# A graph network's first loads: U in one transfer, identity and first stripe ahead of the constants

### Which function is being tuned?

```python
def layer_0(x, W, U, w_scale):
    Ws = 0.5 * (W + jnp.swapaxes(W, -1, -2))
    A = jax.nn.sigmoid(U @ U.T)                  # U is 2048 x 16
    K = Ws * A[None, :, :]
    d = jax.lax.rsqrt(jnp.maximum(K.sum(axis=-1), 1e-12))
    K = K * d[:, :, None] * d[:, None, :]
    return w_scale * jnp.einsum('bnm,bmc->bnc', K, x)

x = _layernorm(x + layer_0(x, adj, U, w_scale))
x = _layernorm(x + layer_1(x, adj, mask, W0, b0, W1, b1, W2, b2, Wout, bout))   # three aggregations over adj
x = _layernorm(x + layer_2(x, adj, weight, bias))                               # adj.T @ (x W)
x = _layernorm(x + layer_3(x, adj, mask, weight, bias, gamma, beta))            # adj @ x, normalised over all graphs
```

### Which lines change?

U comes as one transfer that reads its 16 rows eight times, instead of eight transfers. SyncE asks for the identity (with a semaphore of its own), the first stripe of graph 0 and its features in front of the other constants. ScalarE waits for the identity alone; VectorE waits for the constants, and subtracts on w0s, behind the second stripe. Graph 0's loads stand outside SyncE's loop, which begins at graph 1.

```diff
--- before.py
+++ after.py
@@ -124,6 +124,7 @@
 
 
         u_in = sem("u_in")
+        eye_in = sem("eye_in")
         consts_in = sem("consts_in")
         const_made = sem("const_made")
         b0_in = sem("b0_in")
@@ -289,7 +290,7 @@
 
             return ht[:, :] if s else row_ring[:, :, :].rearrange("p q w -> p (q w)")
 
-        N_CONSTS = 5 + 8 + 2 + 5 + 1 + 1
+        N_CONSTS = 4 + 8 + 2 + 5 + 1 + 1
         W0_STEP = 8
         U_STEPS = W0_STEP + 3 * 4 + 3
 
@@ -368,7 +369,21 @@
                                 sp.wait_ge(row_used[k], n - 1 + OPEN)
                         row_half(b, i, s, q // 2)
 
-            for dst, src in ((ident, ident_in), (w1s, w1), (w2s, w2), (wouts, wout), (mask, mask_in)):
+            def first_loads(b):
+
+                for q in range(Q):
+                    col_block(b, 0, q)
+                    if q % 2 == 0:
+                        row_half(b, 0, 0, q // 2)
+
+            def features(b):
+
+                sp.dma_start(x0[:, :], x_in[bass.ds(b, 1), :, :].rearrange("a p n -> p (a n)")).then_inc(x_in_done, 16)
+
+            sp.dma_start(ident[:, :], ident_in).then_inc(eye_in, 16)
+            first_loads(0)
+            features(0)
+            for dst, src in ((w1s, w1), (w2s, w2), (wouts, wout), (mask, mask_in)):
                 sp.dma_start(dst[:, :], src).then_inc(consts_in, 16)
             for h in range(2):
                 sp.dma_start(w0s[h * C:(h + 1) * C, :], w0).then_inc(consts_in, 16)
@@ -381,15 +396,8 @@
                 sp.dma_start(cbias[:, n, :], v.partition_broadcast(P)).then_inc(consts_in, 16)
             sp.dma_start(wsc[:, :], wscale.partition_broadcast(P)).then_inc(consts_in, 16)
             sp.dma_start(w0row, w0[C - 1, :].partition_broadcast(P)).then_inc(consts_in, 16)
-            with sp.Fori(0, B) as b:
-
-                sp.wait_ge(l2_used, b * T - 2 + OPEN_L2)
-                sp.wait_ge(y_out, (b + 1) * 16)
-                sp.dma_start(x0[:, :], x_in[bass.ds(b, 1), :, :].rearrange("a p n -> p (a n)")).then_inc(x_in_done, 16)
-                for q in range(Q):
-                    col_block(b, 0, q)
-                    if q % 2 == 0:
-                        row_half(b, 0, 0, q // 2)
+            def graph_loads(b):
+
                 sp.wait_ge(proj, b * 2 * EPI + OPEN)
                 sp.wait_ge(u_step, W0_STEP - 1)
                 blocks(b, 1, 1, rows_wait=False)
@@ -413,6 +421,14 @@
                     else:
                         sp.wait_ge(l2_used, b * T + L2_BEFORE[i] + 1 + OPEN_L2)
                     l2_load(b, i)
+
+            graph_loads(0)
+            with sp.Fori(1, B) as b:
+                sp.wait_ge(y_out, (b + 1) * 16)
+                sp.wait_ge(l2_used, b * T - 2 + OPEN_L2)
+                features(b)
+                first_loads(b)
+                graph_loads(b)
 
             sp.wait_ge(y_out, 16 * (B + 1))
             sp.wait_ge(x3_out, 16 * (B + 1))
@@ -961,12 +977,11 @@
             act.sem_inc(y_out, 32)
 
             act.dma_start(pick[:, :], pick_in).then_inc(u_in, 16)
-            for g in range(P // R):
-                act.dma_start(ht[g * R:(g + 1) * R, :], ut).then_inc(u_in, 16)
+            act.dma_start(ht[:, :], ut.unsqueeze(0).broadcast_to([P // R, R, N])).then_inc(u_in, 16)
             for lr in range(2):
                 act.wait_ge(u_step, 4 + lr)
                 nc.scalar.activation(rounded[lr], k_slot[:, lr, :], ACT.Copy).then_inc(u_rounded, 1)
-            act.wait_ge(consts_in, N_CONSTS * 16)
+            act.wait_ge(eye_in, 16)
             nc.scalar.activation(ident16[:, :], ident[:, :], ACT.Copy).then_inc(const_made, 1)
             head(0, 0, 0)
             pair_of_stripes(0, 0, True)
@@ -1223,6 +1238,9 @@
             def layers_0_to_2(b, with_stats=False):
                 for s in range(2):
                     stripe(b, 0, s, first=True, start=(s == 0))
+                if type(b) is int and b == 0:
+                    dve.wait_ge(consts_in, N_CONSTS * 16)
+                    u_next(nc.vector.tensor_tensor(w0s[:, :], w0s[:, :], w0row, ALU.subtract))
                 mean_x(b)
                 with dve.Fori(1, TP) as jj:
                     for s in range(2):
@@ -1273,7 +1291,7 @@
             start_at_one(dve, *row_used, *at_lo, k_done[1], k_done[3], x_lo, y_bias)
             u_next(nc.vector.memset(ones[:, :], 1.0))
             u_next(nc.vector.memset(half_neg[:, :], -0.5))
-            dve.wait_ge(u_in, (1 + P // R) * 16)
+            dve.wait_ge(u_in, 2 * 16)
 
             h1 = xs[:, :, :].rearrange("p t c -> p (t c)").bitcast(BF16)
             u_next(nc.vector.tensor_copy(h1, ht[:, :]))
@@ -1284,10 +1302,6 @@
                 dve.wait_ge(u_rounded, lr + 1)
                 u_next(nc.vector.scalar_tensor_tensor(dst[:, :], rounded[lr], pick[:, 2 * lr + 1:2 * lr + 2],
                                                       k_slot[:, lr, :], ALU.mult, ALU.add))
-            dve.wait_ge(consts_in, N_CONSTS * 16)
-
-
-            u_next(nc.vector.tensor_tensor(w0s[:, :], w0s[:, :], w0row, ALU.subtract))
 
             layers_0_to_2(0)
             with dve.Fori(1, B) as b:
```

### Where does the old version spend its time?

The page is one execution under the profiler, slowest core; times in us unless marked ns, Lnnn a source line. Parts: engine busy times, 40 slices in busy tenths (PEclk is TensorE's granted clock), DMA queues, the critical chain, the costliest instruction groups (busy, mean ns, idle before and its releaser), DMA issues.

```text
span 2395.3 us, 42402 instructions
## 1 busy us (share of the span) xinstructions
PE 2213.9 (92%) x13122; PEld 1037.9 (43%) x13122; DVE 1263.8 (53%) x2597; ACT 986.3 (41%) x2089; POOL 591.8 (25%) x588
## 2 busy tenths in 40 slices
PE   4889999998999989999899989999899998999986
PEld 2344444443445434454444534444344543445354
DVE  7951189323982159721795119832398115962147
ACT  5831078202761047510683117711376104741036
POOL 2420044201441024300342004420144102430014
PEclk9999999999999999999999999999999999999998
DMA  8930689017960389415891179802795038931531
GB/s 231 315 109 18 245 273 288 30 67 272 297 225 27 115 285 304 140 44 197 271 303 56 44 266 295 266 27 73 275 302 193 30 137 279 309 115 44 211 141 71
DMA packets 337741, 430.59 MB, mean 180 GB/s; under 512 B 17234, under 2 KB 280404, under 8 KB 323156
## 3 DMA queue, kind: packets, MB, share of 16 engines
q1 hardware_dynamic: 335056, 419.79, 52.9%
q10 hardware_dynamic: 2564, 8.92, 1.2%
HBM read 416.58 MB, written 12.06 MB: 179 GB/s over the span
## 4 chain that ended last, share of the span: by engine, by line
PE 75%; DVE 8%; DMA 7%; issue 5%; ACT 3%; POOL 1%; ACTq 0%; SPq 0%; POOLq 0%; DVEq 0%
PE acc L548 13%; PE side L440 10%; PE acc L503 9%; PE acc L504 9%; PE acc L505 9%; PE acc L451 8%; PE acc L566 6%; DMA col_ring<-adj 4%; PE side L443 3%; DMA ht<-adj 3%; PE side L493 2%; DVE at L1025 1%; PE side L473 1%; PE side L458 1%; ACT gate L801 1%
## 5 line engine op out<-in xcount | busy, mean ns | idle before, releaser
L1415 POOL TENSOR_TENSOR pair<-pair,gate 128x512 f32<-128x512 f32 x256 | 325.9, 1273 | 627.0 <-DVE pair L1024 599.1
L440 PE MATMUL side<-ident,col_ring 128*128 128x128 f32 x2048 | 341.0, 290 | 101.5 <-DVE at L1025 38.3
L548 PE MATMUL acc<-at,xs 128*64 128x512 f16 x3072 | 390.5, 394 | 27.2 <-DVE xs L1133 24.2
L440 PEld LDWEIGHTS side<-ident,col_ring 128*128 128x128 f32 x2048 | 219.5, 143 | 394.7 <-issue 216.8
L798 ACT ACTIVATE at<-side 128x512 f32 (+1 forms) x512 | 305.9, 597 | 202.4 <-PE side L440 173.4
L503 PE MATMUL acc<-at,pair 128*128 128x512 f16 (+1 forms) x1024 | 388.4, 379 | 0.0
L504 PE MATMUL acc<-at,pair 128*128 128x512 f16 (+1 forms) x1024 | 388.1, 379 | 0.0
L505 PE MATMUL acc<-at,pair 128*128 128x512 f16 (+1 forms) x1024 | 388.1, 379 | 0.0
L1025 DVE TENSOR_TENSOR at<-side,at 128x512 f32 (+1 forms) x512 | 350.0, 684 | 0.0
L801 ACT ACTIVATE gate<-side 128x512 f32<-128x512 f32 x512 | 305.0, 596 | 0.1
L451 PE MATMUL acc<-pair,v 128*64 128x512 f32 x1024 | 273.3, 618 | 6.0 <-POOL v L1428 6.0
(11 more groups left out here) (172 smaller groups left out, 2162.9 us busy)
## 6 DMA issues: line engine op xcount, KB each, us to landing
col_ring<-adj SPq DMA_DIRECT2D x512, 256.0 KB, 5.0
row_ring<-adj SPq DMA_DIRECT2D x128, 512.0 KB, 5.6
ht<-adj SPq DMA_DIRECT2D x128, 512.0 KB, 5.6
pair<-adj SPq DMA_DIRECT2D x40, 1024.0 KB, 7.3
row_ring<-adj SPq DMA_DIRECT2D x32, 1024.0 KB, 5.2
col_ring<-adj SPq DMA_DIRECT2D x24, 1024.0 KB, 6.7
ht<-adj SPq DMA_DIRECT2D x16, 1024.0 KB, 6.0
xs<-adj SPq DMA_DIRECT2D x16, 512.0 KB, 5.0
```

What stands on the lines that cost most here:

```text
L440: mm = nc.tensor.transpose(turn[:, q % 2, t * P:(t + 1) * P], col_ring[:, q, t, :], ident[:, :])
L548: mm = nc.tensor.matmul(acc[g * C:(g + 1) * C, home, :], xs[:, i, part_ * C:(part_ + 1) * C], at[:, h, i, c:c + W], start=(first and n == ...
L1415: nc.gpsimd.tensor_tensor(k, k, gate[:, 0, :], ALU.mult).then_inc(k_done[q], 1)
```

### How fast was the old version?

| | before |
|---|---|
| median of 3 runs | 2398.12 us (2396.8 to 2398.85) |
| profiled execution, time / span | 2397.07 us / 2395.3 us |
| TensorE matmul busy | 2213.9 us (92%) |
| VectorE busy | 1263.8 us (53%) |
| ScalarE busy | 986.3 us (41%) |
| GpSimd busy | 591.8 us (25%) |
| HBM, over the span | 179 GB/s |

### What happened to the run time?

About level: a run takes 0.2% more time than it did.

| | before | changed |
|---|---|---|
| median | 2394.66 us, 22 runs (2387.47 to 2399.71) | 2399.27 us, 22 runs (2392.92 to 2407.14) |
| ratio to before, 95% interval | | 1.002 (1.0011 to 1.0029) |
| profiled execution, time / span | 2397.07 / 2395.3 us | 2397.98 / 2396.2 us |
| TensorE's first transpose starts | 24.56 us | 30.15 us |

Single executions of one kernel differ by 12 to 14 us in this table, and the three runs first given for the kernel before (2398.12) lie in the upper half of its spread; the 22 runs are what the change is measured against. The change made the kernel slower, by 2.6 to 6.9 us, where the forecast had it 3.4 us faster.

What follows compares the result with a forecast made beforehand. U's landing was taken to bound the start: 3.7 us gained by landing it near 10 us, less 0.3 us for the moved subtraction, gives 3.4 us, so 2394.7 us, range 2391.3 to 2398.3.

Steps and rivals of the forecast that it cites:

- U bounds the start: At the start, U's eight copies are the last transfers VectorE waits for, landing at 13.73 us.
- unchanged chain of 10.83 us: From U's landing, VectorE's cast, two subtractions and two roundings run without a gap to TensorE's first transpose at 24.56 us.
- the start's shift is carried on: Work behind the start has no clock of its own, so an earlier start ends the kernel earlier by about as much.
- the moved subtraction: VectorE's subtraction on w0s, 0.29 us, goes behind the second stripe, before the mean; counted as 0.3 us lost, at most 1.2.
- the landing of U "near 10": U, begun near 3 us and needing 5.7 us plus about a microsecond to be noticed, lands near 10, gaining 3.7 us.
- the forecast's 183: U's assumed rate in GB/s beside first stripe and features: half of 366, an estimate, so 5.7 us for 1 MB.
- the constants for what slowed U before: While U flew, full DMA engines carried only 119 GB/s because the small constants went beside it.
- U at the full rate: Better case at the start: U lands near 8 us and the gain passes 0.2%.
- The way named for a slower kernel: 2.5 MB go ahead of U, which lands at 14; 1.2 us lost at second stripe: 2399.6 us; slower had chance 0.04.

### Why was the prediction wrong?

The forecast was 3.4 us faster; measured were 4.6 us slower (2399.27 against 2394.66 us).

**The main cause.** U came 5.59 us later, at 19.32 us instead of 13.73, and TensorE's first transpose with it. It came later because it was asked for in one transfer with the eight copies in its outermost dimension, beside the first stripe and the features, which had been put in front of the constants: its first packet went at 5.4 us instead of 2.7, and then it moved at 82 GB/s instead of 111. What each part does shows in the combinations (start of the cast that waits for U, in us):

| | constants first | first stripe and features first |
|---|---|---|
| U in eight transfers | 13.73 | 15.87 |
| U in one transfer, copies outermost | 14.83 | 19.32 |
| U in one transfer, rows outermost | not run | 13.23 |

The form alone costs 1.10 us, the order alone 2.14; together 5.59, so 2.35 us of it exists only where both meet. The same transfer with its 16 rows in the outer dimension, in the new order, takes 6.09 us off and brings the kernel back to the time of before: ratio 0.9997 (0.9984 to 1.0010), where the change has 1.002 (1.0011 to 1.0029).

**The transfer has half the engines.** When the other loads were held back until U had landed, the engines' mean share was 0.49 and 0.52 in two stretches of 4 us, at 115 GB/s. The Trainium skill (DMA: Bandwidth & Descriptors, Rules for kernel authors) names this: an outermost dimension of c copies, c under 16, confines a transfer to at most c engines. The trace agrees with it in the share, a half for c = 8, and in that 16 rows outermost raised the share of U's queue to 58.3%; no view tells the engines apart. The packet records of the traces agree too: with the copies outermost U has eight packets in flight and hardly ever more, in the other forms up to 16 or 17.

**Half the engines is not shown to be what made it slow.** U's flight, from its 8 KB packets in the records of the six traces:

| U, and what flies beside it | first packet, us | last packet's end, us | GB/s between | mean packets in flight |
|---|---|---|---|---|
| eight transfers, constants (before) | 2.7 | 12.2 | 111 | 13.0 |
| copies outermost, constants | 3.2 | 13.6 | 100 | 7.6 |
| copies outermost, nothing | 3.1 | 12.9 | 107 | 8.0 |
| eight transfers, stripe and features | 3.3 | 14.9 | 90 | 7.2 |
| copies outermost, stripe and features (changed) | 5.4 | 18.2 | 82 | 7.2 |
| rows outermost, stripe and features | 5.5 | 12.0 | 163 | 11.5 |

Beside the constants the eight transfers had 13 packets in flight and the one transfer 7.6, and U moved nearly as fast: each packet of the eight transfers took longer. The queue's lines from 4 to 12 us (packets, MB, share of 16 engines) say the same, first the kernel before, then the same kernel with U in one transfer:

```profile
q10 hardware_dynamic: 208, 0.80, 79.8%
...
q10 hardware_dynamic: 104, 0.85, 48.4%
```

Only the rows outermost made U much faster: 163 GB/s, where the eight transfers beside the same loads, with up to 16 packets in flight as well, moved 90. That edit changed the number of engines and also which rows and which partitions are moved together. No run changes one without the other, so what each gave back of the 6.09 us stays open.

**Where the form and the order add up to more than their sum.** The flight grows by 1.0 us with the form alone, by 2.1 with the order alone and by 3.2 with both, which is hardly more than the sum. The start comes 0.5 us later with the form alone, 0.6 with the order alone, and 2.7 with both: most of the 2.35 us lies there. With the rows outermost U starts as late, at 5.5 us; why a single request behind the stripe's starts so late was not looked into. The longer flight shows in the packets. One of U's is some 8 KB (0.46 MB in 56). Alone in one transfer, U's queue moved 56 packets in 4 us; beside the stripe's loads it moved 41 (12 to 16 us) while it still took 48.6% of 16 engines' time. Each packet so took 0.486 x 16 x 4 us / 41 = 0.76 us instead of 0.488 x 16 x 4 / 56 = 0.56.

**Point by point:**

- The forecast said that U bounds the start, with an unchanged chain of 10.83 us behind it. Right: from the cast to TensorE's first transpose it is 10.83 us in both traces.
- It said that the start's shift is carried on. Right so far as it can be seen: the shift is 5.9 us at 46 us of the span and 5.5 us at the second graph's request for features, and the medians differ by 4.6 us. In four kernels the shift of TensorE's start against 24.56 before lies, with the 0.3 us of the moved subtraction where it moved, within the interval of the time: rows outermost 24.07 us and ratio 0.9997, eight transfers in the new order 26.71 and 1.0008, only U in one transfer 25.66 and 1.0013, the change 30.15 and 1.002.
- It put the moved subtraction at 0.3 us, at most 1.2. Right: 0.32 us.
- The step that failed is the landing of U "near 10", from half of 366 GB/s; it came at 19.32. That rate was read where SyncE's loads of the adjacency ran, and was lent to another transfer. U alone, in the new form, moves at 107 GB/s over its flight, and beside the stripe at 82; not even the rows outermost reached the forecast's 183, with 163. The diff showed the new access pattern, but not one word was given to what it does to the spread over the engines.
- It took the constants for what slowed U before. In the one-transfer form, U arrives at 14.83 with the constants beside it and at 14.00 with almost nothing: they were worth 0.83 us, so there was little to win by moving them. For eight transfers this was not tried, but the trace of the kernel before points the same way: from 8 to 12 us the constants' queue held 15.3% of the engines and U's own 79.4%, for 0.39 MB, which speaks for a transfer that was slow in itself.
- By its own terms U at the full rate (1 MB at 366 GB/s, 2.9 us, begun near 3, a microsecond to be noticed) lands near 7, not "near 8" as the forecast says; nothing hung on it.
- The way named for a slower kernel, the 2.5 MB ahead of U, 2399.6 us, comes close to the 2399.27 measured, but by luck: it had U at 14, about as before, and 1.2 us lost at the second stripe, and it counted from 2398.12 us, 3.5 us above the median of the 22 runs. It meant 1.5 us more than the kernel before; measured were 4.6. The chance of 0.04 for slower by over 0.2% was too small: the measured ratio of 1.002 (1.0011 to 1.0029) sits on that line.

### What carries over to other kernels?

Look at the outermost dimension of a transfer's access pattern before counting its bytes: folding eight requests into one saved 2.8 us of ScalarE's issuing (1.22 us for 4.04), but with the copies outermost U came 5.59 us later, and the same single transfer with its rows outermost brought it 6.09 us earlier again. A bandwidth read in one stretch belongs to the transfers in it; price a transfer by its own row if the trace has one (U's queue moved 0.80 MB in 8 us in the kernel before, 100 GB/s), or by one of the same shape. And what is asked for earlier takes from what is in flight: the loads to put in front are those that the chain waits for first, here U, not the stripe, which nothing waited for in the kernel before.

### What did the runs show of the hardware?

- Half of the engines moved U, alone, at 115 GB/s from 4 to 12 us, 14.4 GB/s for each of eight, where SyncE's loads reached 366 GB/s, 22.9 for each of 16; in eight transfers beside the constants U's queue moved 100 GB/s in the same stretch, with 79.8% of the engines. Why U's packets are slower was not looked into. That its copies read the same 16 rows is not enough by itself: with the rows outermost they are read eight times too, at 163 GB/s beside the stripe.
- SyncE stands while the engines are behind: its request for the features took 6.27 us in the changed kernel, behind the 2 MB of the first stripe, and 0.35 us before. It delayed the constants, which are needed only at 46 us, and no wait for them shows there.

```profile
5.99 6.27 SPq L381 DMA_DIRECT2D y<-x_in x1
```

- From 12 to 16 us of the changed kernel two queues' shares add up to more than the engines' time (62.1 and 48.6%), and SyncE's queue by itself shows 1.08 in the kernel before. So the times of packets overlap on the engines, and a packet's time is no measure of work by itself.
